# A two-layer transformer kernel: six small reorderings at the entry, at a layer boundary and at the last store

**Profiler page.** The page is one execution under the profiler, slowest core; times in us unless marked ns, Lnnn a source line. Parts: engine busy times, 40 slices in busy tenths (PEclk is TensorE's granted clock), DMA queues, the critical chain, the costliest instruction groups (busy, mean ns, idle before and its releaser), DMA issues.

```text
span 1431.9 us, 30200 instructions
## 1 busy us (share of the span) xinstructions
PE 1415.1 (99%) x8769; PEld 1253.3 (88%) x8769; DVE 1021.4 (71%) x2526; ACT 892.9 (62%) x2446; POOL 772.9 (54%) x825
## 2 busy tenths in 40 slices
PE   9999999999999999999999999999999999999998
PEld 7899999998788878889889889889889889889887
DVE  5999999998868875665665665665665665665776
ACT  5888888888555566555555555555556556556711
POOL 2655555555030357665665665665665665665521
PEclk9999999999999999999999999999999999999999
DMA  5533333322345300101001001001012001000201
GB/s 185 164 97 92 96 92 97 90 75 50 111 144 171 97 30 31 59 30 59 29 29 59 29 29 59 29 29 59 29 29 59 29 29 59 29 29 30 82 16 46
DMA packets 56012, 92.60 MB, mean 65 GB/s; under 512 B 6049, under 2 KB 27041, under 8 KB 55969
## 3 DMA queue, kind: packets, MB, share of 16 engines
q1 hardware_dynamic: 55968, 92.06, 21.2%
HBM read 81.82 MB, written 2.10 MB: 59 GB/s over the span
## 4 chain that ended last, share of the span: by engine, by line
PE 93%; DVE 2%; ACT 2%; issue 1%; POOL 1%; DMA 0%; SPq 0%; POOLq 0%; ACTq 0%; DVEq 0%
PE c_bv L101 7%; PE c_bv L102 7%; PE c_bv L103 7%; PE c_bx L101 4%; PE c_bx L103 4%; PE c_bx L102 4%; PE h_bo L903 4%; PE c_by L103 4%; PE c_by L102 4%; PE h_bt L889 4%; PE c_by L101 4%; PE c_bt L2186 3%; PE h_bo L1397 3%; PE a_acc L1397 3%; PE h_bs L101 2%; PE h_bs L103 2%
## 5 line engine op out<-in xcount | busy, mean ns | idle before, releaser
L588 POOL TENSOR_TENSOR h_pr<-h_pr,h_rinv 128x512 f32<-128x512 f32 x128 | 133.6, 1044 | 147.9 <-DVE h_rinv L729 145.7
L1728 POOL TENSOR_TENSOR c_qk<-g_y,c_qk 128x512 fp32r<-128x512 f32 x96 | 124.2, 1294 | 142.2 <-ACT c_qk L1831 142.2
L1577 POOL CAST b_sw_hi<-b_slots 128x512 fp32r<-128x512 f32 (+1 forms) x128 | 73.0, 571 | 158.1 <-DMA b_slots<-in_w_qk 130.0
L1579 POOL TENSOR_TENSOR b_sw_lo<-b_slots,b_sw_hi 128x512 fp32r<-128x512 f32 (+1 forms) x128 | 148.4, 1159 | 10.2
L102 PE MATMUL c_bv<-b_wv_lo,g_xT_hi 128*128 128x256 f32 x496 | 138.8, 280 | 0.0
L101 PE MATMUL c_bv<-b_wv_hi,g_xT_hi 128*128 128x256 f32 x496 | 138.7, 280 | 0.0
L103 PE MATMUL c_bv<-b_wv_hi,g_xT_lo 128*128 128x256 f32 x496 | 138.5, 279 | 0.0
L1939 DVE TENSOR_TENSOR c_bo<-c_bo,g_wo 128x128 f32<-128x128 f32 x128 | 38.3, 299 | 122.6 <-ACT g_wo L1806 121.3
L1831 ACT ACTIVATE c_qk<-g_y 128x512 fp32r<-128x512 f32 x96 | 60.7, 632 | 100.3 <-DVE g_y L1976 69.8
L637 ACT ACTIVATE h_pr<-h_bs,h_nmax 128x256 f32<-128x256 f32 x256 | 119.5, 480 | 2.6 <-DVE h_nmax L724 2.4
L1796 ACT ACTIVATE c_pr<-c_pr,c_rinv 128x128 f32<-128x128 f32 (+1 forms) x256 | 101.9, 448 | 9.0 <-DVE c_rinv L1929 9.0
(11 more groups left out here) (465 smaller groups left out, 5193.4 us busy)
## 6 DMA issues: line engine op xcount, KB each, us to landing
f_wi<-in_w_ffn SPq DMA_DIRECT2D x66, 256.0 KB, 2.7
b_slots<-in_w_qk SPq DMA_DIRECT2D x64, 256.0 KB, 2.9
a_w<-in_w_head SPq DMA_DIRECT2D x28, 352.0 KB, 2.9
h_part<-in_w_ffn SPq DMA_DIRECT2D x32, 264.0 KB, 2.7
b_raw_v<-in_w_v SPq DMA_DIRECT2D x16, 512.0 KB, 4.6
b_raw_o<-in_w_o SPq DMA_DIRECT2D x16, 512.0 KB, 4.7
h_o_mix<-h_o_hi SPq DMA_DIRECT2D x62, 128.0 KB, 2.2
b_ffn_w<-in_w_ffn SPq DMA_DIRECT2D x4, 576.0 KB, 5.9
```

Of the source, the lines that this page charges most:

```text
L588: pool.tensor_tensor(pr[b][:, :, :], pr[b][:, :, :], rinv[b][:, :][:, :, None].to_broadcast([P, 2, S]), ALU.mult)\
L1579: pool.tensor_tensor(self.sw[1][:, a:b], self.slots[:, a:b], f32(self.sw[0][:, a:b]), ALU.subtract)\
L1728: pool.tensor_tensor(lo, src, f32(hi), ALU.subtract).then_inc(s_sumlo, 1)
```

**Starting point.**

- median of 3 runs: 1431.86 us (1431.51 to 1433.43)
- the profiled execution's own time: 1433.7 us
- its span: 1431.9 us
- granted clock, mean: 0.998
- PE busy in the span: 1415.1 us (99%)
- DVE, ACT, POOL busy: 1021.4, 892.9, 772.9 us

**Task.**

```python
x = layernorm(x + L0_attn(x))   # 32 heads; keys and values from one 64-wide latent
x = layernorm(x + L0_ffn(x))    # silu(x Wg) * (x Wu), then Wd, int8-valued weights
x = layernorm(x + L1_attn(x))   # 32 heads, causal, own q, k, v per head
x = layernorm(x + L1_ffn(x))    # x W + b + gated low-rank experts

def L0_attn(h):
    q = (h @ Wq_c.T + bq_c) @ Wq_up.T + bq_up
    kv = h @ Wkv_c.T + bkv_c                # 64 latent + 64 rope
    kvu = kv[..., :64] @ Wkv_up.T + bkv_up  # k_nope, v of every head
    p = softmax(q @ k.T / sqrt(192))
    return sum over heads of (p @ v) @ Wo.T + bo
```

**Change tried.** Six places are changed. (1) In the first half of the latents, each slice's hi by hi products are issued as soon as the hi parts are there, then those with the weights' lo part, then those with the tokens' lo part. (2) The merge of head 1 stands behind the scores of step 0 and no longer in round 0; its copies on DVE and ACT and its scaling on POOL move with it, and PE waits for DVE's copy before the next product in that bank. (3) POOL adds the output bias to the tiles of `res` at other times, the first two ahead of step 0's normalising; the values of step 0 stand ahead of the scores of step 4. Four filler matmuls stand ahead of the first turn and no longer behind it. (4) At the boundary tile 7 is scaled by DVE, tile 6 by ACT as before; POOL forms half of the token sums 2 and 3; half a value product of tile 3 stands behind p7; ACT's order there is changed. (5) POOL's first lo part of head 0 stands behind the token sums. (6) The last tile is computed and stored in two halves of 256 columns, the second issued by ACT.

```diff
-    ADDS = {(0, 0): (0, 1), (0, 1): (2,), (0, 2): (3,), (0, 3): (4,), (1, 0): (5,), (1, 1): (6,), (1, 2): (7,)}
+    ADDS = {(0, -1): (0, 1), (0, 0): (2, 3), (0, 1): (4,), (0, 2): (5, 6), (1, 2): (7,)}
...
     def first_half(self, pe):
-        for c in range(KC):
-            pe.wait_ge(self.s_wlo, c + 1)
-            pe.wait_ge(self.s_xlo, c + 1)
-            for i in range(3):
-                self.product(pe, i, c)
+        xs = self.g["xT"]
+        tok = self.half(0)
+        for c in range(KC - 1):
+            for zw, zx, ready in ((0, 0, ((self.s_whi, c + 1), (self.s_xhi, c + 1))),
+                                  (1, 0, ((self.s_wlo, c + 1),)), (0, 1, ((self.s_xlo, c + 1),))):
+                for sem, value in ready:
+                    pe.wait_ge(sem, value)
+                for i in range(3):
+                    m = self.CHUNKS[i][0]
+                    w = (self.whi, self.wlo)[zw][:, c, m * P:(m + 1) * P]
+                    pe.matmul(self.chunk_banks[i][:, :], w, xs[zx][:, c, tok], start=c == 0 and not (zw or zx),
+                              stop=False, skip_group_check=True)
+        pe.wait_ge(self.s_wlo, KC)
+        pe.wait_ge(self.s_xlo, KC)
+        for i in range(3):
+            self.product(pe, i, KC - 1)
...
+        def is_late(fresh):
+            return fresh is not None and not (isinstance(fresh, int) and fresh == 1)
...
                 lat.constants(pool)
                 rope_part(0)
+                rope_part(1)
+                lat.add_bias(pool, 0, -1)
                 scaled(0, 0)
                 run(pool, round_)
...
                 query(1, 1, 0)          # ACT
+                merged(1)
                 exps(1, 1)
...
                 maxes(0, 0)             # DVE
+                merged_raw(1)
                 inverse(0, 0)
                 lat.latent_lo(dve, 5)
                 maxes(1, 1)
                 query(1, 1, 0)
+                merged_lo(1)
...
                 def round_(h, b):       # PE
                     s = 4 * h + b
+                    first_values = isinstance(s, int) and s == 3
+                    if first_values:
+                        values(0, 0, 0, 0)
...
-                    if fresh is not None:
+                    if is_late(fresh):
                         merge(fresh, pf)
...
                 scores(0, 0, 0, 0)
+                merge(1, 2)
                 lat.chunk(pe, 5)
                 pe.wait_ge(lat.s_clo, 1)
                 scores(1, 0, 1, 0)
                 pe.wait_ge(lat.s_lo, 5)
+                pe.wait_ge(s_graw, 2)
...
                 query(0, 1, 1, second_latents)
+                lat.keep_clock(pe, acc[1], 4)
                 turn(0, 0)
-                lat.keep_clock(pe, acc[1], 4)
...
+            def token_sums():           # POOL, at the boundary
+                pool.wait_ge(s_t, 3 + 2)
+                x = traw[:, 1, :, 0:S]
+                pool.tensor_tensor(traw[:, 2, :, 0:S], x, self.b11[:, :, 0:S], ALU.subtract).then_inc(self.s_b, 1)
+                pool.tensor_tensor(traw[:, 3, :, 0:S], self.b21[:, :, 0:S], x, ALU.subtract).then_inc(self.s_b, 1)
...
                 if more:
                     pool.wait_ge(self.s_in["qk"], 32 * h + 96)
                     self.split_qk(pool, h + 2, 0, [(s_x, 4 * h + 5)])
+                if entry:
+                    token_sums()
+                    pool.wait_ge(s_tslo, 4)
                 if now:
                     rest(h + 1, 0, q0)
...
-                for j in (6, 7):        # ACT
-                    before.scale_centred(act, j)
-                value_hi(1, 1, bs[0])
+                before.scale_centred(act, 6)
                 for i in range(2):
                     before.hi_pair(act, 6, i, turned[6][i])
+                value_hi(1, 1, bs[0])
                 sum_hi(0, 0, 0)
                 token_hi(1, 3 + 4)
                 token_hi(0, 3 + 4)
+                act.wait_ge(self.s_b, 5)
+                token_hi(2, 3 + 5)
                 value_hi(2, 2, bv)
-                token_hi(2, 3 + 5)
-                value_hi(3, 3, bt)
                 copy(0, 1)
+                act.wait_ge(self.s_b, 6)
                 token_hi(3, 3 + 6)
                 copy(0, 2)
+                value_hi(3, 3, bt)
...
                 total(0, 0)             # DVE
+                dve.wait_ge(before.s["xn"], before.tiles + 6)
+                before.scale(dve, 7)
                 for a in (4, 6):
                     token_sums(a)
                 dve.wait_ge(s_t, 3 + 4)
-                dve.tensor_tensor(traw[:, 2, :, :], traw[:, 1, :, :], self.b11, ALU.subtract).then_inc(s_t, 1)
+                dve.tensor_tensor(traw[:, 2, :, S:HALF], traw[:, 1, :, S:HALF], self.b11[:, :, S:HALF],
+                                  ALU.subtract).then_inc(s_t, 1)
                 token_lo(1, 1)
                 token_lo(0, 2)
-                dve.tensor_tensor(traw[:, 3, :, :], self.b21, traw[:, 1, :, :], ALU.subtract).then_inc(s_t, 1)
+                dve.tensor_tensor(traw[:, 3, :, S:HALF], self.b21[:, :, S:HALF], traw[:, 1, :, S:HALF],
+                                  ALU.subtract).then_inc(s_t, 1)
...
-                for i in range(2):      # PE
-                    value(0, 3, i, bt)
+                value(0, 3, 0, bt)
+                value(0, 3, 1, bt, range(0, 2))
                 pe.wait_ge(s_tslo, 1)
                 p6(0)
                 pe.wait_ge(s_tslo, 2)
                 p5(0)
                 pe.wait_ge(s_tslo, 3)
                 p7(0)
+                value(0, 3, 1, bt, range(2, KC))
                 pe.wait_ge(s_tslo, 4)
                 p4(0)
...
-                dve.tensor_scalar(yo[1][:, :], rows[:, :], mean[:, 0:1], rstd[:, 0:1], ALU.subtract, ALU.mult)\
-                   .then_inc(s_yo, 1)
+                for cols in halves:
+                    dve.tensor_scalar(yo[1][:, cols], rows[:, cols], mean[:, 0:1], rstd[:, 0:1], ALU.subtract,
+                                      ALU.mult).then_inc(s_yo, 1)
...
+                if isinstance(t, int) and t == NT - 1:     # SP
+                    sp.wait_ge(s_yo, NT)
+                    sp.dma_start(out[t, :, halves[0]], yo[u][:, halves[0]]).then_inc(s_out[u], 16)
...
+            act.wait_ge(s_yo, NT + 1)
+            act.dma_start(out[NT - 1, :, halves[1]], yo[1][:, halves[1]]).then_inc(s_out[1], 16)
```

More of the change, by code:

```diff
@@ L564, in rope_part @@
                     need(pool, s_glo, h)
-                    if tail_index(h) is None:
+                    if tail_index(h) is None and is_late(h):
                         need(pool, s_qlo, 2 * h)
@@ L598, in round_ @@
                     head, _ = merged_next(h, b)
-                    if head is not None:
+                    if is_late(head):
                         rope_part(head)
@@ L625, in merged @@
                     act.wait_ge(s_gpool, h + 1)
+                    if not is_late(h):
+                        need(act, s_qmm, 2 * h)
                     act.activation(merged_weights(h)[0][0][:, :, :], gm[:, :, :], ACT.Identity).then_inc(s_ghi, 1)
@@ L706, in merged_bias @@
                     factors = weights(h)[3]
+                    if not is_late(h):
+                        need(dve, s_qlo, 2 * h)
                     dve.scalar_tensor_tensor(out=terms[:, :], in0=factors[:, 0, :], scalar=SCALE0,
@@ L851, in merge @@
                     loaded(pe, h)
-                    need(pe, s_qlo, p)
+                    need(pe, s_qlo, 1 if isinstance(h, int) and h == 1 else p)
                     for a in range(2):
@@ L967, in round_ @@
                         pe.wait_ge(lat.s_clo, 2)
-                    if has(s - 3, NS):
+                    if has(s - 3, NS) and not first_values:
                         _, p3, _, c3 = at(h, b, -3)
@@ L1736, in unit @@
                 more, now = has(h + 2, NH), has(h + 1, NH)
+                entry = isinstance(h, int) and h < 0
                 if more:
@@ L1739, in unit @@
                     self.split_qk(pool, h + 2, 0, [(s_x, 4 * h + 5)])
+                if entry:
+                    token_sums()
+                    pool.wait_ge(s_tslo, 4)
                 if now:
                     rest(h + 1, 0, q0)
-                if more and not (isinstance(h, int) and h < 0):
+                if more and not entry:
                     self.combine(pool, h + 2)
@@ L1749, in unit @@
                     self.split(pool, "o", gr, [(s_omm, 8 * gr)])
-                if isinstance(h, int) and h < 0:
-                    pool.wait_ge(s_tslo, 4)
                 if more:
@@ L2136, in p3, with value @@
                 product(h, 3, self.S4, tokens(1, 1), by, False, s_y)
-            def value(gr, b, i, bank):
+            def value(gr, b, i, bank, chunks=range(KC)):
                 pe.wait_ge(s_volo["v"], gr + 1)
                 a = (2 * b + i) * P
-                for kc in range(KC):
+                for kc in chunks:
                     x = (xhi[:, kc, a:a + P], xlo[:, kc, a:a + P])
@@ L2145, in value @@
```

(12 more changed lines are left out.)

**Estimate beforehand.** PE, busy for 99% of the span, was taken as the bound, with gains only where it idles: entry 2.2, boundary 1.0, end 0.1, sum 3.3 us, giving 1428.5 us, 1427.0 to 1430.6 in 8 of 10 cases.

**Outcome.** About level: a run takes 0.22% less time than it did.

The changed kernel takes 1428.97 us in the median of 22 runs (1427.51 to 1433.81), the kernel before 1432.62 us in as many (1431.47 to 1434.41). The ratio is 0.9978, 95% interval [0.9972, 0.9984]: 3.15 us less, between 2.3 and 4.0 (the medians differ by 3.65 us). The profiled execution of the changed kernel took 1428.5 us, its span is 1426.7 us. The two spans differ by 5.2 us, more than the times do, so a part of that difference belongs to the two executions and not to the change. One execution of the kernel before, timed beside the last two experiments, took 3613.05 us, a slow run that their ratios leave out.

The account below looks back on a forecast made before the run.

Parts of the forecast that it names:

- the entry: Before the loop over the heads: first products 0.4, merge of head 1 1.1 and POOL's adds 0.7, together 2.2 us.
- the boundary to layer 1: Ahead of the fourth product in the shared bank: half sum 0.6 and tile scaled by DVE 0.4, together 1.0 us.
- the first products: At the entry: hi products fill PE's 0.37 us wait for the second slice's lo part, about 0.4 us.
- the halved store: At the end: first store 0.25 us earlier, less a second instruction's start; 0.2 us at most, 0.1 taken.
- PE bounds the loops: PE is busy without a gap in the loop over the heads, so time is gained only where PE idles.
- The merge moved: At the entry: merge of head 1 behind the first scores; query 1.56 us earlier, merge's 0.44 us paid earlier, 1.1 us remain.
- POOL's order: At the turn at 43.39: POOL's adds moved ahead remove PE's 0.69 us wait for POOL, counted as 0.7 us.
- The tile scaled by DVE: At the boundary to layer 1: scaling a tile by DVE brings 0.4 us.
- The half sum: At the boundary: DVE loses half of a 1.22 us sum ahead of the fourth shared-bank product, 0.6 us.
- The fear that POOL's later work would take the gain back: At the boundary: new POOL waits give the rest of the gain back, part of the 1434.9 us case; slower 0.03.

Follow-up runs that it names:

- the last two experiments: Entry's moves with POOL's old order, 0.9997, 1431.49 us; changed kernel with both last-store halves issued by SP, 0.997, 1428.25 us; both against the kernel before.

**Why the prediction was right.**

The direction and the places were right, and the size was met in part by luck: 3.3 us less was forecast and 3.15 us [2.3, 4.0] measured, at 1428.97 us where 1428.5 was said. The main cause is the entry: with the merge of head 1 behind the first scores and POOL's adds moved ahead, the stretch from the first merge to a turn near 312 us shrinks from 299.2 to 299.4 us (three executions) to 296.9 to 297.0 (four), 2.1 to 2.5 us, and that part alone made the kernel 2.4 us faster (0.9983 [0.9974, 0.9992]). The second is the boundary to layer 1, 25.8 to 24.6 us in every execution with that change, 1.2 us. But several terms of the sum were off, and two of them (the first products, the halved store) had their mechanism wrong.

- **PE bounds the loops, so what the entry gains is kept: right.** The forecast took it from PE busy 256 of 256 us in the loop over the heads. The wait of PE at the turn behind the loop was 0.20 us with and without the gain. The stretch from that turn to the feed-forward part took 40.6 to 40.7 us, and the one from layer 1's first scores to the last scaling 906.0, in all eight profiled executions.
- **The merge moved, 1.1 us forecast: undersized a little.** Moved with POOL's old order it gave 1.3 to 1.5 us (297.85 against 299.17 to 299.40). The forecast followed one chain, query copy, merge, copies, next query; from the first merge to that query it was 17.89 us and became 16.67, 1.2 us less. It left out the wait of 0.70 us for ACT's exponentials 3 us later, which shrank to 0.21 us. The values of step 0, now issued just ahead of those scores, fill 0.5 us of PE there; how much of the gain is theirs was not tried apart.
- **POOL's order, 0.7 us forecast: undersized.** It is worth 0.9 us (297.85 against 296.93). The forecast took the one wait of 0.69 us that the trace of the kernel before had. But with the merge moved PE comes earlier, and meets two waits for POOL, 0.59 and 0.69 us. A wait read before the first move is not the wait that stands after it.
- **First products by parts, 0.4 us forecast for filling a wait of 0.37 us: the mechanism was not borne out, and the size is not shown.** That wait came from the late landing of the second slice, on which ACT began at 5.96 to 7.56 us in eight executions. Only in the two with a landing later than 7 us does the trace name a wait there, and one of them is a kernel with the parts, where PE waits the same 0.37 us for the hi part:

```profile
8.75 0.70 PE L385 MATMUL h_bt<-g_xT_hi,p_whi 128*128 128x512 f32 x2 [0.37 <-ACT g_xT_hi L282]
```

Paired by landing, the first merge began at 14.13 us without the parts and 14.14 with them (ACT at 5.96 and 6.02), at 14.53 without and 13.83 and 14.49 with them (6.34, 6.39, 6.45), at 15.42 without and 14.99 with them (7.28, 7.56). So they bring between nothing and 0.7 us. What is seen in each is that the first product starts at 5.5 to 5.7 us instead of 5.9 to 6.2, without waiting for DVE's lo parts. As a single change it measured 0.9994 [0.9985, 1.0004], which excludes neither nothing nor 0.4 us.

- **The boundary, 1.0 us forecast: 1.2 us, by other waits than the one named.** The tile scaled by DVE, put at 0.4 us, brought 0.7: the turn of tile 7 had waited 0.72 us for ACT, and begins 10.00 us behind the first product of layer 1 instead of 10.68. The half sum, put at 0.6 us, was set against the wait of 0.73 us of the fourth product in the shared bank. But that wait was not for DVE, whose last lo part for it was done at 518.39 us; it was for ACT's copy of the third product, done at 519.37, just ahead of the product at 519.46:

```profile
515.81 2.58 DVE L2000 TENSOR_TENSOR b_ts<-c_traw,b_ts 128x1024 fp32r<-128x1024 f32 x2
...
518.77 0.60 ACT L1825 ACTIVATE g_y<-c_bx 128x512 f32<-128x512 f32 x1 [1.63 <-PE c_bx L103]
```

From the third product to the fourth it is 2.38 us before and 2.39 after: the wait is still there in length, and filled with the half value product, which the sum had left out. What DVE sets is the third product. It begins when DVE's lo part is done, and comes 1.22 us earlier behind the first product of layer 1, 0.7 by the turn and some 0.5 by the shorter sums (1.23 and 1.22 us, now 0.76 and 0.68). No run takes the parts of this change singly. The fear that POOL's later work would take the gain back did not come true.

- **The halved store, 0.1 us of gain forecast: wrong in sign by the trace.** From the last scaling to the end it took 4.13 us in the changed kernel and 3.38 to 3.78 in the six executions with a whole store. The forecast counted only that the first half is ready 0.25 us earlier, and took ACT's queue for equal to SP's. ACT began to issue its half 0.77 us behind the start of the scaling, and the half landed after 2.9 us; with both issued by SP, the second was issued 0.83 us behind it, the halves landed after 2.3, and the end took 3.6. So it is the late landing of the second half that costs, some 0.5 us, and even without ACT nothing was gained over one whole store of 3.4 to 3.8. This rests on one execution with ACT: the ratios, 0.9978 [0.9972, 0.9984] with ACT, 0.997 [0.996, 0.998] with SP, 0.9966 [0.9952, 0.998] whole, lie in that order but overlap. Whether the queue of ACT or its first use makes the half late is open. The Trainium skill says in "DMA: Bandwidth & Descriptors", section "Issuing engines are not separate DMA queues", that DMAs of different issuing engines interleave on the same 16 DMA engines, and that issuing from two saves only the sequencer's time; here the traces agree that the second issuing engine bought nothing.

The terms as measured, 2.35 for the entry's moves and 1.2 for the boundary, less 0.5 for the store, make 3.05 us, and up to 3.75 with the parts, both inside the interval. The forecast had 1.8, 1.0 and 0.1, and 0.4 for the parts: its total was good by luck, because a term of the wrong sign and one that is not shown stood against two that were too small.

The profiled spans differ by 5.2 us and not 3.15. Most of the rest arose in stretches where the change does nothing. The input landed 0.9 us earlier in the changed kernel's execution. The feed-forward part took 141.51 us in the one before and 140.59 in the changed one, while it spans 139.3 to 141.7 in all eight, without regard to the change. Two things went with a longer one. In the two longest (141.51, and 141.68 with the merge moved alone) the granted clock of PE fell to its lower level, 1.2 GHz, for about 3 us, some 10 us into it. Here are the ten microseconds from 360 in the kernel before and in the one with the first products by parts, whose feed-forward part took 139.25 us (columns: busy PE, PEld, DVE, ACT, POOL, then the granted clock, DMA share, GB/s):

```profile
360.00:370.00 10.00, 9.16 (x30) 5.15 (x28) 8.91 (x21) 4.80 (x7) 1.45 (x2) 0.83 0.00 0
360.00:370.00 10.00, 9.16 (x45) 5.63 (x44) 9.65 (x22) 5.15 (x8) 1.45 (x2) 1.00 0.00 0
```

PE is equally busy in both, but with 30 matmuls and not 45; the same turn of four matmuls (`a_acc<-g_ident,g_res`) took 1.06 us in the first and 0.60 in the second. The clock fell right behind a wait of PE of 0.84 us for ACT; the other six executions have the same wait at full clock, so what decides is not shown. In the next two (140.59 in the changed kernel, 140.69 with both halves by SP) PE waited 1.1 and 0.7 us for weights instead. In the changed kernel's chain of waits there:

```profile
443.97 5.37 DMA f_wi<-in_w_ffn
...
449.36 0.64 ACT f_w_hi L1216
...
450.14 2.07 PE h_bo L1427 x8
```

A load of 256 KB took 5.37 us, where the page before has 2.7 us in the median. The clock does not explain the measured gain: of the timed executions with a mean granted clock of 0.999 the changed kernel's ten took 1428.4 us in the mean, and the kernel before's 1432.5 (fifteen) and 1432.1 (eight) in the two sessions of the experiments.

**What to carry to other kernels.**

Where an engine is busy without a gap in the loops, look for its idle time at the entry, at the stage boundaries and at the end, and check it by lengths between two marks of the same work, which here repeated to 0.2 us while whole runs spread over 2 us and more. Before a difference between two profiles is put down to a change, read the granted clock of each stretch: the two executions with 3 us at the lower level were some 2 us longer in that stretch, more than the whole boundary change gained. When several waits stand in one chain, recompute each from the state that the move ahead of it leaves, since removing one lets the engine run into the next. A last store gains little from being cut: before giving a half to another engine's queue, measure how late that half lands.

**What the runs showed of the hardware.**

DVE instructions with both inputs in SBUF took longer while POOL read SBUF. In the timelines of DVE and of POOL before:

```profile
32.39 0.86 DVE L714 TENSOR_TENSOR h_gm_lo<-h_gm,h_gm_hi 128x256 fp32r<-128x256 f32 x1 [0.41 <-ACT h_gm_hi L626]
33.18 1.12 DVE L707 SCALAR_TENSOR_TENSOR h_terms<-a_w 128x128 f32<-128x128 f32 x1
44.16 0.74 DVE L707 SCALAR_TENSOR_TENSOR h_terms<-a_w 128x128 f32<-128x128 f32 x1
...
32.93 1.22 POOL L588 TENSOR_TENSOR h_pr<-h_pr,h_rinv 128x512 f32<-128x512 f32 x1
43.29 1.47 POOL L275 TENSOR_TENSOR g_res<-g_res,a_bo 128x512 f32<-128x512 f32 x1
```

and of DVE after, at times when POOL stood idle (between 30.24 and 31.10, and between 39.45 and 41.26):

```profile
30.94 0.26 DVE L730 SCALAR_TENSOR_TENSOR h_terms<-a_w 128x128 f32<-128x128 f32 x1
39.69 0.41 DVE L737 TENSOR_TENSOR h_gm_lo<-h_gm,h_gm_hi 128x256 fp32r<-128x256 f32 x1
40.71 0.28 DVE L730 SCALAR_TENSOR_TENSOR h_terms<-a_w 128x128 f32<-128x128 f32 x1
```

The same instruction (`h_terms`) takes 0.26 to 0.28 us when it begins with POOL idle, and 1.12 when it begins at 33.18 inside POOL's scaling, which ends at 34.15. POOL's add, 1.28 us as a rule, took 1.47 beside it. The Trainium skill's page "GPSIMD Engine Reference", section "1. Specifications", says that POOL's SBUF interfaces are shared with VectorE, with contention when a DVE instruction has two SBUF inputs; these rows agree. It bears on the main cause: `h_gm_lo` of head 1, for which PE waited 0.97 us in the kernel before, took 0.86 us beside POOL's add and scaling (31.70 to 34.15), and the same instruction for head 2 took 0.41 us after, while POOL was idle. So up to 0.45 us of that wait (an estimate from these two rows) was DVE held up by POOL. After the change it still took 0.77 us for head 1, but PE no longer waited for it. What DVE gained from POOL's new order was not measured apart.
